# Other order of VectorE's work behind a tile's products and in the first splits of the tables; the last two lookups behind the first gathered unit

## The diff under test

In the periods of tiles 1 to 15, unit c0 is turned ahead of lookups l3 and l4, so the ring uses go h0, c0, h1, c1. Layers 2 and 3 stand one place earlier among the products. VectorE makes the next tile's first one-hot ahead of the copy of y, does the squares behind the copy of c0, and makes the second one-hot behind the copy of c7 (it stood behind the copy of c1). At the start, VectorE adds the row starts for tiles 1 to 15 and makes the first one-hot behind the copy of c1, and not ahead of the first split. The transpose of the last bias and last weights (`ends`) moves behind period 1, with its copy on ScalarE. ScalarE picks pairs behind c0 and moves the features behind h1.

```diff
--- before.py
+++ after.py
@@ -36,9 +36,9 @@
     if t == 0:
         order = "c0 c1 c2 c3 c4 c5 l0 l1 l2 c6 c7"
     elif t == 1:
-        order = "d0 l0 d1 d2 l1 d3 d4 l2 d5 d6 l3 d7 l4 c0 c1 f c2 c3 c4 c5 c6 c7 1"
+        order = "d0 l0 d1 d2 l1 d3 d4 l2 d5 d6 d7 c0 l3 l4 f c1 c2 c3 c4 c5 c6 c7 1"
     elif t < n_tiles:
-        order = "d0 l0 d1 d2 l1 d3 d4 2 l2 d5 d6 l3 3 d7 l4 c0 c1 f c2 c3 c4 c5 c6 c7 1"
+        order = "d0 l0 d1 d2 l1 d3 2 d4 l2 d5 3 d6 d7 c0 l3 l4 f c1 c2 c3 c4 c5 c6 c7 1"
     else:
         order = "d0 d1 d2 2 d3 d4 d5 3 d6 d7"
     return [(x[0], int(x[1:] or 0)) for x in order.split()]
@@ -421,6 +421,9 @@
 
             def layer2(t, i):
                 pe.wait_ge(hid1_moved, at((t - 1) * C1, C1, t, i))
+                if t == 2:
+
+                    pe.wait_ge(ends_moved, 1)
                 if t > 2:
 
                     pe.wait_ge(y_moved, at(t - 2, 1, t, i))
@@ -484,9 +487,9 @@
                         layer3(t, i)
 
             period(0)
+            period(1)
             pe.wait_ge(ends_landed, 32)
             pe.transpose(hid2_ps[:, 0, 0:2 * C2], ends[:], ident[0:2 * C2, 0:2 * C2]).then_inc(ends_turned, 1)
-            period(1)
             for t in range(2, TILES):
                 period(t)
             period(TILES)
@@ -548,32 +551,34 @@
 
             dve.wait_ge(ids_landed[0], 32)
             dve.tensor_tensor(rows_all[:, 0:1, :], ids_all[:, 0:1, :], starts_of(1), ALU.add).then_inc(rows_known, 1)
-            dve.wait_ge(ids_landed[1], 16)
-            dve.tensor_tensor(rows_all[:, 1:, :], ids_all[:, 1:, :], starts_of(TILES - 1), ALU.add).then_inc(rows_known, 1)
             dve.wait_ge(row_ints_made, 1)
             dve.tensor_copy(row_no[:], row_int[:]).then_inc(row_nos_made, 1)
-            dve.wait_ge(row_nos_made, 1)
-            make_one_hot(0, 0)
-            make_one_hot(1, 1)
             split(0)
 
             for t in range(TILES):
                 for kind, k in ring_uses(t, TILES, N):
                     if kind == "h" and k == 0:
+                        if t + 1 < TILES:
+
+                            dve.wait_ge(ring_ready, DC * use_no[t, "h", k] + DC)
+                            make_one_hot(t + 1, k)
                         if t > 1:
                             move_y(t - 2)
-                        if t + 1 < TILES:
-
-                            dve.wait_ge(ring_ready, DC * use_no[t, "h", k] + DC)
-                            make_one_hot(t + 1, k)
                     move_turned(dve, dve.tensor_copy, 0, t, kind, k)
-                    if kind == "h" and k == 0 and t:
+                    if kind == "c" and k == 0 and t:
                         square(t - 1)
                     if kind == "c":
                         for j in split_after(t, k):
                             split(j)
-                    if kind == "c" and k == 1 and 0 < t < TILES - 1:
-                        dve.wait_ge(ring_ready, DC * use_no[t, "h", 1] + DC)
+                    if t == 0 and kind == "c" and k == 1:
+                        dve.wait_ge(ids_landed[1], 16)
+                        dve.tensor_tensor(rows_all[:, 1:, :], ids_all[:, 1:, :], starts_of(TILES - 1), ALU.add).then_inc(rows_known, 1)
+                        dve.wait_ge(row_nos_made, 1)
+                        make_one_hot(0, 0)
+                    if kind == "c" and k == UNITS - 1 and t < TILES - 1:
+
+                        if t:
+                            dve.wait_ge(ring_ready, DC * use_no[t, "h", 1] + DC)
                         make_one_hot(t + 1, 1)
             move_y(TILES - 2)
             square(TILES - 1)
@@ -619,21 +624,21 @@
                     relu2(t - 2)
                 for kind, k in ring_uses(t, TILES, N):
                     move_turned(act, act.copy, 1, t, kind, k)
-                    if kind == "h" and k == 0 and t:
+                    if kind == "c" and k == 0 and t:
                         pick_first(t - 1)
                     if kind == "c":
                         for j in split_after(t, k):
                             split(j)
-                    if kind == "c" and k == 1 and t:
+                    if kind == "h" and k == 1 and t:
                         move_feature(t - 1)
-                if t == 0:
+                if t == 1:
+                    act.wait_ge(weights_landed, 48)
+                if t:
+                    relu1(t - 1)
+                if t == 1:
                     act.wait_ge(ends_turned, 1)
                     act.copy(ends_sb[:], hid2_ps[:, 0, 0:2 * C2]).then_inc(ends_moved, 1)
                     act.wait_ge(ends_moved, 1)
-                else:
-                    if t == 1:
-                        act.wait_ge(weights_landed, 48)
-                    relu1(t - 1)
             relu2(TILES - 2)
             pick_first(TILES - 1)
 
```

More of the change, by code:

```diff
@@ L562, in _ @@
                     if kind == "h" and k == 0:
-                        if t > 1:
-                            move_y(t - 2)
                         if t + 1 < TILES:
@@ L568, in _ @@
                             make_one_hot(t + 1, k)
+                        if t > 1:
+                            move_y(t - 2)
                     move_turned(dve, dve.tensor_copy, 0, t, kind, k)
-                    if kind == "h" and k == 0 and t:
+                    if kind == "c" and k == 0 and t:
                         square(t - 1)
```

## What the kernel has to compute

```python
e = jnp.stack([tbl_0[ids[:, 0]], tbl_1[ids[:, 1]],
...
iu, ju = jnp.triu_indices(32, k=1)
z = jnp.einsum('bnd,bmd->bnm', e, e)[:, iu, ju]      # 496 products per sample
h = jnp.concatenate([z, dense_ctx], axis=1)          # 512 features
h = jnp.maximum(h @ W_top1 + b_top1, 0.0)            # 512 x 512
h = jnp.maximum(h @ W_top2 + b_top2, 0.0)            # 512 x 256
y = h @ W_top3                                       # 256 x 1
```

## Baseline

| what | value |
|---|---|
| median of three runs | 652.69 us (652.69 to 654.97) |
| the profiled execution | 654.57 us, span 652.3 us |
| TensorE matmul busy | 538.7 us (83%), 13701 instructions |
| TensorE weight load busy | 504.7 us (77%) |
| VectorE busy | 224.3 us (34%) |
| ScalarE busy | 153.6 us (24%) |
| GpSimd busy | 443.1 us (68%), of it 434 gathers 442.3 us |
| granted TensorE clock, mean | 0.987 of full speed |

### Profiler output for the unedited kernel

One profiled execution on the slowest core, in us unless ns is written; L12 is line 12 of the kernel. 1 busy time (PEld: TensorE's weight loads), 2 busy tenths in 40 slices (PEclk: granted clock), 3 DMA queues, 4 the chain that ended last, 5 costly groups with the idle time before them and its releaser, 6 DMA issues.

```text
span 652.3 us, 29068 instructions
## 1 busy us (share of the span) xinstructions
PE 538.7 (83%) x13701; PEld 504.7 (77%) x13701; DVE 224.3 (34%) x512; ACT 153.6 (24%) x308; POOL 443.1 (68%) x441
## 2 busy tenths in 40 slices
PE   1147479989899898989898998889999898989976
PEld 0036378879788888979798888778889898878975
DVE  0465615070613407070513306070422407070311
ACT  1064304031221304031221304031220404031221
POOL 6777605777777777777777777757777777777400
PEclk9999699999999999999999999999999999999997
DMA  5565712333333333333333333333333333323200
GB/s 153 174 164 195 241 45 71 109 114 109 111 108 112 101 109 107 109 110 108 111 108 113 107 109 104 109 100 108 106 110 111 106 110 111 109 84 108 76 4 2
DMA packets 27299, 71.01 MB, mean 109 GB/s; under 512 B 9638, under 2 KB 9786, under 8 KB 27052
## 3 DMA queue, kind: packets, MB, share of 16 engines
q0 software_dynamic: 20832, 56.91, 30.9%
q1 hardware_dynamic: 6348, 12.24, 5.2%
HBM read 69.11 MB, written 0.01 MB: 106 GB/s over the span
## 4 chain that ended last, share of the span: by engine, by line
PE 65%; DVE 19%; DMA 8%; issue 7%; ACT 1%; SPq 0%; DVEq 0%
PE ring_ps L378 27%; PE dots_ps L397 14%; DVE one_hot L510 11%; PE ring_ps L362 8%; PE feat_ps L418 8%; PE hid_ps L429 5%; DVE turned L501 3%; DMA ids_all<-in_ids 3%; DMA loaded<-in_table 3%; DVE squares L529 3%; DMA ends<-in_W_top 2%; PE hid_ps L436 1%; DVE picked L273 1%; DVE parts L518 1%; DVE loaded L516 1%
## 5 line engine op out<-in xcount | busy, mean ns | idle before, releaser
L339 POOL DMA_INDIRECT rows<-in_table,rows_all x434 | 442.3, 1019 | 169.3 <-issue 126.1
L378 PE MATMUL ring_ps<-one_hot,parts 125*128 125x128 bf16 x3744 | 227.5, 222 | 9.4 <-issue 5.2
L378 PEld LDWEIGHTS ring_ps<-one_hot,parts 125*128 125x128 bf16 x3744 | 215.1, 99 | 13.5 <-issue 10.6
L362 PE MATMUL ring_ps<-ident,rows 128*128 128x128 f32 x868 | 111.9, 282 | 75.1 <-DVE turned L501 58.7
L362 PEld LDWEIGHTS ring_ps<-ident,rows 128*128 128x128 f32 x868 | 98.2, 145 | 84.8 <-issue 81.7
L501 ACT COPY turned<-ring_ps 128x384 f32<-128x384 f32 (+2 forms) x159 | 91.8, 602 | 177.3 <-PE dots_ps L397 134.4
L397 PE MATMUL dots_ps<-turned 128*32 128x32 f32 x8192 | 111.7, 200 | 18.2 <-issue 16.0
L543 DVE COPY y_row<-hid_ps 1x128 f32<-1x128 f32 x16 | 6.3, 392 | 345.8 <-PE hid_ps L436 345.8
L397 PEld LDWEIGHTS dots_ps<-turned 128*32 128x32 f32 x8192 | 93.5, 110 | 34.4 <-issue 23.7
L501 DVE COPY turned<-ring_ps 128x384 f32<-128x384 f32 (+2 forms) x159 | 94.9, 620 | 15.0 <-PE ring_ps L362 8.9
L510 DVE TENSOR_SCALAR one_hot<-hot_ids,row_no 125x384 bf16<-125x384 int32 (+1 forms) x248 | 79.2, 387 | 13.9 <-PE ring_ps L378 13.9
(11 more groups left out here) (36 smaller groups left out, 80.8 us busy)
## 6 DMA issues: line engine op xcount, KB each, us to landing
rows<-in_table,rows_all POOLq DMA_INDIRECT x434
loaded<-in_table SPq DMA_DIRECT2D x10, 500.0 KB
hot_ids<-in_ids SPq DMA_DIRECT2D x16, 312.5 KB
w_sb<-in_W_top SPq DMA_DIRECT2D x1, 1024.0 KB, 15.8
w_sb<-in_W_top SPq DMA_DIRECT2D x1, 512.0 KB, 9.0
out<-y_row SPq DMA_DIRECT2D x16, 0.5 KB
ids_all<-in_ids SPq DMA_DIRECT2D x1, 240.0 KB, 21.4
dense_sb<-in_dense_ctx SPq DMA_DIRECT2D x1, 128.0 KB, 11.7
```

The costliest lines, as they stand in the source:

```text
L339: pool.indirect_dma_start(rows[n % UNITS][:, a, :], None, table, bass.IndirectOffsetOnAxis(ap=rows_all[:, t, f:f + 1], axis=0),).then_inc( ...
L362: last = pe.transpose(ring_ps[use % RING][:, c, a, :], rows[k][:, a, c * P:(c + 1) * P], ident[:])
L378: last = pe.matmul(ring_ps[use % RING][:, c, h - slots[0], :], parts[:, x, h, v, c * P:(c + 1) * P], one_hot[:, v, h, :], start=(v == 0 an ...
```

## Expected

The prediction took GpSimd's gathers, about 35.8 us per tile, to bound the steady part: they begin at 84.6 us, last 499 to 583.6, then about 4.5 for landing and turning and 30.0 to the end give 618 us, range 603 to 632.

## On the chip

Run time went down by 6.8%.

The kernel takes 608.73 us (605.18 to 611.34, four runs) where it took 652.69 us: 0.932 of the time, 95% interval 0.926 to 0.937. The profiled execution took 609.65 us, with a span of 607.4 us.

A forecast was written before the change was run, and what follows sets the result against it.

The forecast's parts named there:

- TensorE's two waits per tile for VectorE's copies: Inside a tile, TensorE's stalls of 1.20 and 1.58 us around the second one-hot both go, 2.8 us per tile.
- The gather of 3.5 us once per tile: On GpSimd, one gather per tile takes 3.52 us where 0.95 is usual, held by VectorE's eight back-to-back 384-wide comparisons.
- The 384-wide comparisons stay as they are: In the steady part, GpSimd still needs about 35.8 us per tile, so only its waits of about 12 us are gained.
- The start-up gains 12 us to the products: At start-up, earlier splits and end weights give 12 us; two lookups fewer ahead give 5.6; tile 2's gathers begin at 84.6.
- The sum: Whole kernel: gathers begin at 84.6 us, last 499 to 583.6, then about 4.5 and 30.0 us, giving 618 us.
- The third term: Behind the last gather: landing and turning take about 4.5 us, as before the change.
- The case named on the other side of the range: In the steady part, the held gather vanishes and TensorE's loop of 33.2 us sets the time: about 598 us.
- The slower case: In each tile TensorE waits 1.5 us more for the squares, no start-up gain, clock lowered: 675 us; chance of slower 0.02.

## Afterwards

### Why the prediction was right in direction and too high by 9 us

The main cause of the gain is the place of VectorE's two one-hots inside a tile, not TensorE's order: with both one-hots moved and the start-up part, but TensorE's order inside the tiles and VectorE's squares left as they were, the kernel took 604.4 us beside 655.2, ratio 0.921 (0.916 to 0.927), and the whole change has 0.932 (0.926 to 0.937). The steady part gave 34.4 us of the 44.9 by which the span fell, and the start, up to the first layer of tile 0, 8.9. The order works in two ways: TensorE's turns no longer wait for copies behind a one-hot (58.7 us of such waits before, 5.0 after), and GpSimd's gathers are no longer held once per tile (12 gathers over 2 us before, none after). The forecast was 618 us, range 603 to 632; measured were 608.7 us.

- **TensorE's two waits per tile for VectorE's copies, 2.8 us, would go.** They went, but the reason given, that the second one-hot sits between two copies, holds for the second wait alone. The first one ends at 285.44 us in the tile shown before the change, and the second one-hot starts only at 286.73; it came from the first one-hot, which stood behind the copy of y and pushed the copies back. Moving only the second one-hot behind c7 took the second away (640.2 us beside 651.8), and making only the first one-hot ahead of the copy of y took the first away (631.3 us beside 651.8), 6 us more than 14 waits of 1.0 us make.
- **The gather of 3.5 us once per tile is held by VectorE's back-to-back comparisons.** Right that the comparisons hold it, and incomplete, since they do so only in some orders. A held gather ends 0.1 to 0.8 us behind the last comparison wherever it is held. The Trainium skill, page "SBUF — State Buffer", section "SBUF: two separate sides", says that VectorE in a two-port mode keeps GpSimd from writing the descriptors of its DMAs until it releases the shared port; the held gathers agree with that, though no run shows in which mode the comparisons run. The same section says that the lock is held for the whole instruction. Here a held gather outlasts eight comparisons of 0.33 us each, so in these runs it was held over a row of instructions; beside the same comparisons in the kernel after the change gathers took 0.95 to 1.13 us, and the measurement decides.
- **The 384-wide comparisons stay as they are, so GpSimd still needs about 35.8 us per tile and TensorE runs up against it.** This is the main step that failed. The comparisons stayed, the hold did not: inside the tiles it came only where the first of them started while the copy of y still ran. With only the copy of y put back ahead of them, 13 gathers over 2 us were back, GpSimd's pace was 36.0 us per tile and the kernel took 629.7 us (0.965 of before). With the copy still ahead, but a wait for its end in between, there was none, and it took 620.6 us. After the change GpSimd's pace is 34.07 us. So the gain of the steady part is 34.4 us where 12 were forecast. Why the start inside the copy matters stays open.
- **The start-up gains 12 us to the products, and 5.6 more to the gathers of tile 2, which begin at 84.6 us.** The 12 us are right for the products: the first ones start at 63.15 us, not at 74.87. The gathers began at 87.8 where it was 102.2, 14.4 us sooner and not 17.6. Of all that, the first layer of tile 0 came 8.9 us sooner. With the start-up part alone the kernel took 641.8 us beside 651.8.
- **The sum.** By its own terms: begin of the gathers 84.6, measured 87.8 (+3.2); their length 499, measured 479.6 (-19.4); from the last gather to the last turn 4.5, measured 11.7 (+7.2); from there to the end 30.0, measured 28.4 (-1.6). Together -10.6 us, from 618 to the span of 607.4. The third term grew because the gathers were no longer what TensorE waited for: once start-up was over it did not wait for gathered rows at all. One term was mis-sized by 19 us and two others took up about half of that, so that the total missed by 9 us and stayed inside the range is partly luck.
- **The case named on the other side of the range, the held gather vanishes and TensorE's loop of 33.2 us gives 598 us,** named half of what happened: the hold vanished. But 33.2 us could not have set the time. It is 36.05 less 2.8, and 36.05 us is near the shortest tile before the change (35.98); twelve periods have a mean of 36.80. And 27 gathers at 1.25 us are 33.8 us even without a hold, which is more than 33.2. With TensorE's order inside the tiles kept, GpSimd was never idle for more than 0.3 us between gathers from tile 2 on, and a period was 33.84 us. After the whole change the period is 34.07 us: TensorE's matmuls are busy for 395.3 of the 408.9 us of twelve periods (32.9 us per period), and it stands idle for 0.9 to 1.5 us in about every second tile with no releaser shown, mostly in the products. So both loops are now within 0.3 us of each other, and a further gain on TensorE alone would meet the gathers.
- **The slower case, a new wait for the squares in each tile,** did not come: in a middle tile the features' transpose starts at 298.53 us, as the last lookup ends (298.70).

### What to carry to other kernels

When two engines' loops have nearly the same length, taking the waits out of one is worth only what the other allows: here two parts of VectorE's order took 20.5 and 11.6 us off alone and the start-up part 10.0, a product of ratios of 0.938, and together they gave 0.921. If a GpSimd-issued DMA has a record far over its usual length, look at which VectorE instructions run at that time and how they join the one ahead of them; here a different instruction ahead of them freed it, and so did a wait for that one's end. Count each loop's own minimum too: here 27 gathers at 1.25 us, 33.8 us per tile, are the next limit. When a change moves several engines' orders at once, try each engine's part alone, since one of them may be doing nothing.

### What the runs showed of the hardware that was not expected

- Eight 384-wide comparisons (0.33 us apart) hold a gather until 0.12 to 0.83 us behind the last of them when the first starts inside a running one-row copy out of PSUM. That was so in 48 of 52 tiles of four kernels, with gathers of 2.3 to 3.6 us. Of the other four tiles one had no gather near, in two the next gather started 0.49 and 0.62 us behind the first comparison, and in one a gather that started 0.06 us ahead of it took 0.95 us all the same.
- The same comparisons behind a wait lengthen the gathers beside them to 1.13 us at most, where 0.95 is usual (none over 2 us in four kernels). At start-up, where the first of them starts 0.08 us before the end of an addition or subtraction in SBUF, no gather was over 1.39 us. Why the copy out of PSUM differs, or its longer overlap of 0.15 to 0.18 us, was not found.
- Eight 256-wide comparisons, 2.3 to 2.6 us in all, did not hold a gather in any of the kernels (none over 1.06 us), though in the tiles they stood directly behind a 384- or 512-wide copy out of PSUM.
- A wait of VectorE for its own last instruction, which puts the first comparison 0.2 us later in each tile, made the kernel faster: 620.6 us (0.948 of before, 0.943 to 0.953) with it, 629.7 us (0.965, 0.961 to 0.969) without.
